# Attention probabilities transposed and split two units at a time

### What does this kernel compute?

```python
q = rms_norm((hidden_states @ Wq).reshape(B, S, 16, 128), q_norm_w)
k = rms_norm((encoder_hidden_states @ Wk).reshape(B, S, 4, 128), k_norm_w)
v = (encoder_hidden_states @ Wv).reshape(B, S, 4, 128)
k, v = jnp.repeat(k, 4, axis=2), jnp.repeat(v, 4, axis=2)
scores = jnp.einsum('bqhd,bkhd->bhqk', q, k) * scale
probs = jax.nn.softmax(scores, axis=-1)
out = jnp.einsum('bhqk,bkhd->bqhd', probs, v).reshape(B, S, 2048)
return out @ Wo
```

### Which lines change?

TensorE's step, ScalarE's step and VectorE's step no longer turn and split unit u in every step. In steps with odd u they do it for u - 1 and u, one after the other; in even steps they do none. The transposes stay ahead of the value product of their step. The waits inside the called functions and all buffers are the same.

```diff
@@ ScalarE, step(it, u)
-                if at := home(it, u, U):
-                    transposed_hi(*at)
+                if u % 2 == 1:
+                    for n in (u - 1, u):
+                        if at := home(it, n, U):
+                            transposed_hi(*at)
                 if at := home(it, u + 2, U):
                     exp(*at)
@@ VectorE, step(it, u)
-                if at := home(it, u, U):
-                    transposed_lo(*at)
+                if u % 2 == 1:
+                    for n in (u - 1, u):
+                        if at := home(it, n, U):
+                            transposed_lo(*at)
@@ TensorE, step(it, u)
                 if u % 2 == 0 and (at := home(it, u - 3, U)):
                     weigh_values(*at)
-                if at := home(it, u, U):
-                    turn(*at)
+                if u % 2 == 1:
+                    for n in (u - 1, u):
+                        if at := home(it, n, U):
+                            turn(*at)
                 if u % 2 == 1 and (at := home(it, u - 3, U)):
                     weigh_values(*at)
```

### Where does the old version spend its time?

How to read it: one execution, slowest core, us unless ns; L and a number is a source line. 1 busy time by engine, 2 the same in 40 slices (tenths; PEclk the granted TensorE clock), 3 DMA queues, 4 the chain that set the end, 5 groups by cost and what they waited for, 6 DMA issues and landing times. The chain is left out here.

```text
span 2066.4 us, 29415 instructions
## 1 busy us (share of the span) xinstructions
PE 1894.1 (92%) x9720; PEld 1591.7 (77%) x9720; DVE 1295.1 (63%) x2568; ACT 818.1 (40%) x1663; POOL 333.1 (16%) x263
## 2 busy tenths in 40 slices
PE   5676859999699999999999999999696999999998
PEld 4455647877588888888888888888475888888887
DVE  7677566444377777777777777777664444444433
ACT  4433353434355555554555455545232222222211
POOL 3666611101020012101210122000000000000000
PEclk9789879999899999999999999999898999999999
DMA  3323130000101001100110000000201101110102
GB/s 122 138 86 142 82 128 21 1 0 1 29 23 42 20 20 41 41 20 20 41 41 20 20 31 14 15 20 11 76 1 38 35 3 38 38 37 0 37 8 74
DMA packets 47946, 81.42 MB, mean 39 GB/s; under 512 B 4481, under 2 KB 21249, under 8 KB 46609
## 3 DMA queue, kind: packets, MB, share of 16 engines
q1 hardware_dynamic: 47888, 80.68, 11.8%
HBM read 59.70 MB, written 20.97 MB: 39 GB/s over the span
## 5 line engine op out<-in xcount | busy, mean ns | idle before, releaser
L1185 ACT ACTIVATE prob<-p_s,a_bias,q_rs 128x512 f32<-128x512 f32 x256 | 199.3, 778 | 35.9 <-DVE a_bias L1248 35.7
L90 PE MATMUL e_h<-xt_hi,e_w_hi 128*128 128x512 f32 x512 | 204.4, 399 | 3.0 <-DVE e_w_lo L1755 3.0
L91 PE MATMUL e_h<-xt_lo,e_w_hi 128*128 128x512 f32 x512 | 202.7, 396 | 0.0
L92 PE MATMUL e_h<-xt_hi,e_w_lo 128*128 128x512 f32 x512 | 202.2, 395 | 0.0
L1119 POOL TENSOR_TENSOR q_rs<-q_ms,power 128x4 f32<-128x4 f32 x64 | 75.3, 1176 | 712.3 <-DVE q_ms L1236 712.3
L1193 ACT ACTIVATE pt_hi<-p_t 128x512 fp32r<-128x512 f32 x256 | 152.8, 597 | 66.9 <-PE p_t L1354 66.9
L1241 DVE TENSOR_REDUCE neg_max<-p_s 128x1 f32<-128x512 f32 x256 | 174.4, 681 | 1.7 <-PE p_s L92 1.7
L1262 DVE TENSOR_TENSOR pt_lo<-p_t,pt_hi 128x512 fp32r<-128x512 f32 x256 | 174.5, 682 | 0.8 <-ACT pt_hi L1193 0.8
L1761 DVE TENSOR_TENSOR e_h<-e_h,e_silu 128x512 f32<-128x512 f32 x64 | 44.2, 691 | 207.3 <-PE e_h L92 207.2
L1231 DVE SCALAR_TENSOR_TENSOR q_lo<-p_q,qw,q_hi 128x512 fp32r<-128x512 f32 x64 | 48.0, 751 | 169.1 <-ACT q_sq L1179 169.1
L1354 PE MATMUL p_t<-ident,prob 128*128 128x128 f32 x1024 | 153.6, 272 | 0.5 <-DVE prob L1257 0.5
(11 more groups left out here) (239 smaller groups left out, 4836.5 us busy)
## 6 DMA issues: line engine op xcount, KB each, us to landing
keys_split<-k_out SPq DMA_DIRECT2D x4, 2048.0 KB, 6.4
values_split<-v_out SPq DMA_DIRECT2D x4, 2048.0 KB, 11.3
k_in<-keys_split SPq DMA_DIRECT2D x16, 512.0 KB, 4.9
v_in<-values_split SPq DMA_DIRECT2D x32, 256.0 KB, 2.8
e_w_raw<-in_L_ffn_gate_up_proj SPq DMA_DIRECT2D x8, 1024.0 KB, 5.6
c_raw<-in_ctx_t SPq DMA_DIRECT2D x4, 1024.0 KB, 6.2
x<-in_x SPq DMA_DIRECT2D x4, 1024.0 KB, 8.8
w2q<-in_w_t SPq DMA_DIRECT2D x4, 1024.0 KB, 7.9
```

The source lines that it names most:

```text
L90: pe.matmul(out, lhs_hi, rhs_hi, start=start, stop=False)
L91: pe.matmul(out, lhs_hi, rhs_lo, start=False, stop=False)
L92: return pe.matmul(out, lhs_lo, rhs_hi, start=False, stop=stop)
L1185: act.activation(prob[:, u % 4, :], p_s[u % 4][:, :], ACT.Exp, bias=bias[:, u:u + 1], scale=q_rs[:, u // TT % 2, u % TT:u % TT + 1], accum ...
```

### How fast was the old version?

| what | value |
|---|---|
| median of 3 runs | 2065.97 us (2064.25 to 2066.18) |
| span of the profiled execution | 2066.4 us |
| TensorE busy | 1894.1 us (92%) |
| VectorE busy | 1295.1 us |
| ScalarE busy | 818.1 us |
| one transpose, `p_t<-ident,prob` L1354 | x1024, mean 272 ns |
| high part of a unit, ScalarE L1193 | x256, mean 597 ns |
| low part of a unit, VectorE L1262 | x256, mean 682 ns |

### Did it help?

Run time went up by 1.4%.

The changed kernel takes 2094.39 us (2093.83 to 2094.84, 4 runs), the kernel before 2066.07 us (4 runs). The ratio is 1.0136, 95% interval 1.0122 to 1.0151: 28.3 us slower. The forecast was 2070.5 us.

What follows compares the result with a forecast made beforehand. The prediction took TensorE to bound the attention. It added 4.5 us for the late residual add and 0.5 us for longer pipeline ends, and subtracted 0.5 us: 2066.0 + 4.5 + 0.5 - 0.5 = 2070.5 us, range 2064 to 2079.

Steps and rivals of the forecast that it cites:

- What bounds the kernel: In the attention, TensorE bounds the kernel, busy in all 200 us from 1000 to 1200 us at granted clock 1.00.
- No gain from joining transposes: On TensorE, entering and leaving a row of transposes costs about nothing, so joining 128 pairs gives 1 us at most.
- Direction: Whole kernel: chance 0.48 of slower by over 0.2%, 0.40 of within 0.2%, 0.12 of faster by over 0.2%.
- All other waits keep room: In the attention, waits other than the projection's for the residual add keep room; turns, splits, softmax chain have over 0.7 us.
- the late add: VectorE's residual add moves by 0.16 us; the projection needing it waits, estimated 0.07 us for each of 64 groups, 4.5 us.
- The first iteration was priced like the others: The estimate of 0.07 us covered each of 64 groups of four units, with no separate figure for the first iteration.
- longer ends of the pipeline: At the ends of the pipeline, the change adds some 0.5 us.

### Why was the prediction wrong?

The change made the kernel 28.3 us slower (2094.4 against 2066.1 us). The main cause is a collision: VectorE's shift, the product of a unit's negated maximum and its query scale (two tensors of 128 x 1 in SBUF) that the exponential waits for, was pushed, by the second split now in front of it, behind the start of GpSimd's subtraction, which makes the low part of a head's weights, and was then held until that ended. This happened to 22 of 256 shifts, at 0.96 to 0.99 us instead of 0.16 us. With GpSimd's subtraction made to wait for the shift, and nothing else altered, the changed kernel took 2076.7 us: some 17 to 18 of the 28 us are this collision, 1.6 us of them through a stretch at a lower clock that this kernel didn't have. With the shift written with one tensor operand, at the same place beside the subtraction, it took 0.21 us and the kernel 2080.9 us. In what follows a group is the work on four units, one head; there are 64, and the first four make the first iteration.

- **What bounds the kernel: right.** The prediction said TensorE, so that a change of order loses only by a new wait of it. TensorE was busy in 200.00 of 200 us at granted clock 1.00 before; every loss found but the 1.6 us at a lower clock was TensorE waiting. In the first iteration it waited for VectorE even before.
- **No gain from joining transposes, 1 us at most: right as far as shown.** They start 0.11 us apart in rows of four and in rows of eight, and no run was faster than the kernel before.
- **Direction: right, size wrong.** The forecast was 2070.5 us with a range up to 2079 us.
- **The failed step was "All other waits keep room: turns, splits and the softmax chain have over 0.7 us."** It put everything but the late add at nothing. It moved the shift by 0.6 us with its duration kept, and asked only whether its consumers had room. It did not ask what GpSimd does at the new time. The trace before had the answer: in one such group the shift started at 1001.88 us, the subtraction at 1002.16 us, and 22 normalises that met such a subtraction took 0.56 to 1.42 us instead of 0.48 us, where there was room for it. After the change the subtraction started 0.32 us ahead of the shift, and the block moved from the normalise to the shift, where there was none. The 19 groups of later iterations with a long shift took 14.57 us instead of 13.78 us. The Trainium skill, "SBUF — State Buffer", "Who interferes with whom", states that "A DVE instruction with two SBUF inputs contends with a GpSimd instruction that reads SBUF", and in its "Summary: rules for kernel authors" that the second one to issue fully blocks until the first finishes. The trace agrees: 0.96 to 0.99 us beside the subtraction, 0.21 us with one tensor input.
- **The first iteration was priced like the others, at 0.07 us a group.** There the projections are missing, TensorE has less to do, and the chain through VectorE sets the pace. Its four groups took 50.3 us instead of 44.8 us. With the shift alone freed they still took 47.8 us, since the normalise behind it was held up to 1.10 us; with the subtraction behind the shift, 45.8 us.
- **The late residual add: right in kind, mis-sized.** The prediction had VectorE's addition of a projection tile to `x` come late for the next projection, at 0.07 us for each of 64 groups, 4.5 us. It had two splits ahead of the next maximum, rightly, but the even unit's is the first of them, not the second. Without the collision it measured 0.14 to 0.15 us a group (13.90 against 13.76 us), about 8 us. With the add put at the head of its step, and the shift with one tensor operand, groups fell from 13.91 to 13.79 us and the kernel took 2072.7 us. One part of the missing size is seen after the change: from the start of the shift to that of the add it is 0.10, 0.21, 0.29 or 0.32 us, and the groups are 13.78, 13.90, 13.97 and 14.00 us long accordingly. Where it is 0.32 us the trace shows 0.16 us in which VectorE waited for nothing that the profile names; what takes this time stays open. Before, it lay inside the 0.20 to 0.46 us that this add waited for TensorE anyway.
- **How the parts add up.** In the profiled executions the attention grew by 26.3 us: 17.2 us went with the subtraction made to wait for the shift; of the other 9.1 us, 8.2 us lie in the 59 groups behind the first iteration (the late add) and 1.0 us in the first iteration. Outside the attention they differ by 0.2 us, where the prediction had put 0.5 us for longer ends of the pipeline. With VectorE's pairs put alone into the old kernel (transposes and high parts unpaired) it took 2078.8 us: also 22 long shifts, 14.13 us in the 19 groups, 13.76 us in the others. The 0.44 us of transposes between the two projections absorbed the late add and half of the collision. Joining the transposes took this room away.

The timeline after, of an ordinary group with the slow start of the add:

```profile
1146.76 0.16 DVE L1250 TENSOR_TENSOR a_bias<-neg_max,q_rs 128x1 f32<-128x1 f32 x1
...
1147.08 0.75 DVE L1277 SCALAR_TENSOR_TENSOR x<-p_q,gates,x 128x512 f32 x1 [0.16 <-issue]
...
1147.88 0.19 PEld L90 LDWEIGHTS p_q<-wo_hi,o_hi 128*128 128x128 f32 x1 [0.38 <-DVE x L1277]
```

Whether the row of eight would be free with one split per step stays open: the one kernel that spread the splits made a new wait for the transposes' bank and took 2158.0 us.

### What carries over to other kernels?

When an instruction of VectorE moves in time, lay GpSimd's timeline beside its new place, not only its consumers': a product of 128 x 1 with two operands in SBUF paid 0.8 us for meeting a subtraction of 1.29 us. An operation that takes unusually long in the trace before, as the normalise here with 1.42 instead of 0.48 us, can show that such a meeting already happens at a place with room. Put such operations ahead of GpSimd's, give them one tensor operand, or let the block fall on an operation with room: one wait put before GpSimd's subtractions took the changed kernel from 2094.4 to 2076.7 us. And work between a read and the next write of a bank is room for somebody else's chain, even where that work itself can stand anywhere.

### What did the runs show of the hardware that was not expected?

- In these traces a block by GpSimd lasted until its instruction ended, however small the blocked one was: a shift of 0.16 us, started 0.32 us into a subtraction of 1.29 us, became 0.99 us. The normalise, 128 x 512 from SBUF to SBUF with one tensor operand, was held too (1.22 instead of 0.48 us), while a shift of 128 x 1 with one tensor operand was not (0.21 us). Where the normalise started first, by 0.04 to 0.16 us, the subtraction was the longer one: 1.47 to 1.60 us instead of 1.26 to 1.30 us, in the kernel before and after.
- One wait was followed by a lower clock. In the first iteration after the change TensorE waited 1.87 us for a normalise; some 1.4 us after it began again, its matmuls of 512 columns started 0.43 instead of 0.23 us apart for 3.4 us, 1.6 us in all. The windows view, the kernel after:

```profile
588.50:590.50 2.00, 2.00 (x6) 1.56 (x5) 0.99 (x4) 0.00 (x0) 0.00 (x0) 0.50 0.00 0
```

  The granted clock is 0.50, the lower of the two levels (1.2 GHz). The kernel before had 1.00 in the same stretch, after shorter waits (between 581 and 590 us the longest was 0.49 us):

```profile
588.50:590.50 2.00, 2.00 (x17) 1.82 (x16) 1.01 (x2) 2.00 (x4) 0.00 (x0) 1.00 0.00 0
```

  That the wait brought the clock down isn't shown. With the shift of one tensor operand TensorE waited 1.73 us there and the clock stayed at 1.00, and with VectorE's pairs alone it was 0.50 for 3.4 us after waits of 0.65 and 0.52 us.
